# Layer 0's mixer in a two-layer transformer kernel: loads split and reordered, projections in two halves of tokens, gates folded into weights, two steps moved from VectorE to ScalarE

## The diff under test

Loads: x in two parts, the first modulation matrix in two, in another order. Layer norm: reciprocal roots for two tiles at a time. Modulation columns: the four of the first normalisation as the first job, the other twelve as one job after the first `front`. Projections: the first half of tokens waits for two turned groups, and `dt` comes after it; the time-step chain on VectorE lies between the convolutions of the two halves. Gate rows: inside chunks 0 and 1; `ga` and `norm_w` are multiplied into W_out, `gb` into sw2 and into the experts' outputs, so that the additions to x take one operation instead of two. `Xs`, the scaling by decay, and the copy of the turned output (`ygT`) run on ScalarE instead of VectorE; the copy of the experts' outputs runs on VectorE instead of ScalarE, with the gate in it. Waits on x follow the banks (`taken`) instead of semaphores of their own.

```diff
     jobs = [("modcol", 0)]
     jobs += [("hT", "mix", g) for g in range(NT // 2)]
-    jobs += [("dt",)]
     for n in range(2):
         jobs += [("xbc", n, m) for m in range(5)]
         jobs += [("z", i) for i in range(4 * n, 4 * n + 4)]
-    jobs += [("modcol", 1), ("modrow", 0), ("modrow", 1)]
+        jobs += [("dt",)] if n == 0 else []
     front = lambda c: [("xtok", c), ("misc", c), ("seg", c)]
-    jobs += front(0)
+    jobs += front(0) + [("modcol", 1)]
     for c in range(NT):
         jobs += [("yoff", c), ("ydiag", c), ("state", c)]
+        jobs += [("modrow", c)] if c < 2 else []
         jobs += [("ygT", c - 1)] if c else []
         jobs += front(c + 1) if c + 1 < NT else []
...
             sp.dma_start(vectors[:, :], vectors_d).then_inc(loaded["vectors"], 16)
-            sp.dma_start(x, x_d[0].rearrange("(i p) d -> p i d", p=P)).then_inc(loaded["x"], 16)
+            x_rows = x_d[0].rearrange("(i p) d -> p i d", p=P)
+            wmod0_rows = wmod0_d.rearrange("(k p) n -> p k n", p=P)
+            sp.dma_start(x[:, 0:4], x_rows[:, 0:4]).then_inc(loaded["x0"], 16)
+            sp.dma_start(wmod[:, 0, :, 0:512], wmod0_rows[:, :, 0:512]).then_inc(loaded["wmod0"], 16)
             sp.dma_start(consts[:, :], consts_d).then_inc(loaded["consts"], 16)
-            sp.dma_start(wmod[:, 0], wmod0_d.rearrange("(k p) n -> p k n", p=P)).then_inc(loaded["wmod0"], 16)
+            sp.dma_start(x[:, 4:NT], x_rows[:, 4:NT]).then_inc(loaded["x1"], 16)
             sp.dma_start(W_in, W_in_d.rearrange("(k p) n -> p k n", p=P)).then_inc(loaded["W_in"], 16)
+            sp.dma_start(wmod[:, 0, :, 512:1536], wmod0_rows[:, :, 512:1536]).then_inc(loaded["wmod0_rest"], 16)
             sp.dma_start(wmod[:, 1], wmod1_d.rearrange("(k p) n -> p k n", p=P)).then_inc(loaded["wmod1"], 16)
...
+            early_columns = (0, 128, 256, 384)
+            late_columns = (768, 896, 1024, 1152)
+
+            def mod_columns(job, parts):
+                ps = claim(job)
+                for j, (l, at) in enumerate(parts):
                     for k in range(KD):
                         last = mm(ps[:, j:j + 1], wmod[:, l, k, at:at + P],
                                   small[:, 2 * l + k:2 * l + k + 1], k == 0, k == KD - 1)
-                last.then_inc(is_filled(("modcol", l)), 1)
+                last.then_inc(is_filled(job), 1)
 
             pe.wait_ge(sc_ready, 1)
-            mod_columns(0)
+            pe.wait_ge(loaded["wmod0"], 16)
+            mod_columns(("modcol", 0), [(0, at) for at in early_columns])
+            pe.wait_ge(loaded["consts"], 16)
...
 
             pe.wait_ge(loaded["W_in"], 16)
-            for g in range(NT // 2):
-                taken(pe, ("hT", "mix", g))
-            ps = claim(("dt",))
-            for i in range(NT):
-                for k in range(KD):
-                    last = mm(ps[:, i * NH:(i + 1) * NH], hT_of(k, i),
-                              W_in[:, k, 1152:1156], k == 0, k == KD - 1)
-            last.then_inc(is_filled(("dt",)), 1)
             for n in range(2):
+                for g in range(2 * n, 2 * n + 2):
+                    taken(pe, ("hT", "mix", g))
                 for m in range(5):
...
-
-            mod_columns(1)
-            pe.wait_ge(scb_ready, 1)
-            for l in range(2):
+                if n == 0:
+                    for g in range(2, NT // 2):
+                        taken(pe, ("hT", "mix", g))
+                    ps = claim(("dt",))
+                    for i in range(NT):
+                        for k in range(KD):
+                            last = mm(ps[:, i * NH:(i + 1) * NH], hT_of(k, i),
+                                      W_in[:, k, 1152:1156], k == 0, k == KD - 1)
+                    last.then_inc(is_filled(("dt",)), 1)
+
+            def mod_rows(l):
                 ps = claim(("modrow", l))
                 for j, at in enumerate((512, 1280)):
                     for k in range(KD):
                         last = mm(ps[:, j * D:(j + 1) * D], sc_b[:, 2 * l + k, :],
                                   wmod[:, l, k, at:at + D], k == 0, k == KD - 1)
                 last.then_inc(is_filled(("modrow", l)), 1)
...
+                pe.wait_ge(wout_scaled, 1)
                 taken(pe, ("ygT", c))
...
-            pe.wait_ge(loaded["W_out"], 16)
             front(0)
+            pe.wait_ge(loaded["wmod0_rest"], 16)
+            pe.wait_ge(loaded["wmod1"], 16)
+            mod_columns(("modcol", 1), [(0, at) for at in late_columns] + [(1, at) for at in early_columns + late_columns])
+            pe.wait_ge(scb_ready, 1)
...
                 pe.wait_ge(mt_ready, c + 1)
-                pe.wait_ge(xdt_ready, 2 * c + 2)
+                pe.wait_ge(xdt_ready, 2 * c + 1)
...
                 pe.wait_ge(xs_ready, c + 1)
                 pe.wait_ge(misc_act, c + 1)
                 mm(ps[0:NS, :], B_tok[:, c % 2, :], Xs[:, c % 2].rearrange("p h d -> p (h d)")).then_inc(is_filled(("state", c)), 1)
+                if c < 2:
+                    mod_rows(c)
...
-
-
-            ac(small[:, 4:8], a_log, ACT.Exp).then_inc(a_exp, 1)
-            eng.wait_ge(dt_abs, 1)
-            ac(dtb[:, 2, :], dtb[:, 1, :], ACT.Exp, scale=-1.0).then_inc(dt_exp, 1)
+                if n == 0:
+                    ac(small[:, 4:8], a_log, ACT.Exp).then_inc(a_exp, 1)
+                    eng.wait_ge(dt_abs, 1)
+                    ac(dtb[:, 2, :], dtb[:, 1, :], ACT.Exp, scale=-1.0).then_inc(dt_exp, 1)
...
                 ac(B_tok[:, c % 2, :], bank(("misc", c))[:, 0:NS], ACT.Copy).then_inc(misc_act, 1)
                 if c:
-                    eng.wait_ge(xs_ready, c)
+                    eng.wait_ge(mt_ready, c)
                 landed(eng, ("seg", c))
                 ac(Lm, bank(("seg", c)).rearrange("p (h d) -> p h d", h=NH), ACT.Exp).then_inc(is_drained(("seg", c)), 1)
+                taken(eng, ("seg", c))
+                eng.wait_ge(xdt_ready, 2 * c + 1)
+                for h in range(NH):
+                    last = ac(Xs[:, c % 2, h, :], Xdt[:, c % 2, h, :], ACT.Copy, scale=Lm[:, h, P - 1:P])
+                last.then_inc(xs_ready, 1)
+
+            def mod_rows(l):
+                job = ("modrow", l)
+                landed(eng, job)
+                if l:
+                    eng.wait_ge(g_ready, l)
+                ac(g_row[:, l, :], bank(job), ACT.Copy)
+                ac(g_abs, bank(job), ACT.Abs).then_inc(is_drained(job), 1)
+
+            def turn_yg(c):
+                job = ("ygT", c)
+                landed(eng, job)
+                if c == 0:
+                    eng.wait_ge(zeroed, 16)
+                else:
+                    landed(eng, ("mixout", c - 1))
+                ac(ygT, bank(job).rearrange("p (k t) -> p k t", k=4), ACT.Copy).then_inc(is_drained(job), 1)
...
             for c in range(NT):
+                if c < 2:
+                    mod_rows(c)
+                if c:
+                    turn_yg(c - 1)
                 if c + 1 < NT:
...
                 if e + 1 < E:
                     expert_act(e + 1)
-                landed(eng, ("eout", e))
-                ac(oe[:, e, :], bank(("eout", e))[:, 0:D], ACT.Copy).then_inc(is_drained(("eout", e)), 1)
                 taken(eng, ("eout", e))
...
+            for g in range(NT // 2 + 1):
+                if 2 * g < NT:
+                    if g % 2 == 0:
+                        eng.wait_ge(loaded[f"x{g // 2}"], 16)
+                    stats("mix", 2 * g)
+                    stats("mix", 2 * g + 1)
+                if g:
+                    normalise("mix", 2 * g - 2, xn[:, 2 * g - 2, :])
+                    normalise("mix", 2 * g - 1, xn[:, 2 * g - 1, :])
+                if g == 2:
+                    mod_columns(("modcol", 0), mod_col[:, 0:4])
...
+            def time_steps():
+                job = ("dt",)
+                landed(eng, job)
+                tt(d3(0), bank(job)[:, 0:32].rearrange("p (i h) -> p i h", h=NH), bc8(dt_bias),
+                   ALU.add).then_inc(is_drained(job), 1)
+                taken(eng, job)
+                stt(dtb[:, 1, :], dtb[:, 0, :], -1.0, dtb[:, 0, :], ALU.mult, ALU.max).then_inc(dt_abs, 1)
 
...
 
-            for n in range(2):
-                for m in range(5):
-                    conv(n, m)
+            for m in range(5):
+                conv(0, m)
+            time_steps()
+            eng.wait_ge(loaded["consts"], 16)
...
             eng.wait_ge(a_exp, 1)
             stt(d3(10), d3(9), -1.0, bc8(small[:, 4:8]), ALU.mult, ALU.mult).then_inc(dt_ready, 1)
+            for m in range(5):
+                conv(1, m)
...
                 tt(MT[:, b], Lm, over_heads(Gm), ALU.mult).then_inc(mt_ready, 1)
-                eng.wait_ge(xdt_ready, 2 * c + 2)
-                tt(Xs[:, b], Xdt[:, b], Lm[:, :, P - 1].unsqueeze(2).to_broadcast([P, NH, P]), ALU.mult).then_inc(xs_ready, 1)
-
-            def turn_yg(c):
-
-                job = ("ygT", c)
-                landed(eng, job)
-                if c == 0:
```

(129 more changed lines are left out.)

4 lines of the change are left out of this document (removed).

## The program it belongs to

```python
mod = (_silu(L0_c) @ L0_wmod).reshape(L0_c.shape[0], 6, 1, -1)
sa, ca, ga, sb, cb, gb = (mod[:, 0], mod[:, 1], mod[:, 2], mod[:, 3], mod[:, 4], mod[:, 5])
ga = (2 * (ga >= 0) - 1) * jnp.maximum(jnp.abs(ga), 0.25)      # and gb alike
h = _layernorm(x, axis=-1) * (1 + ca) + sa
x = x + ga * _L0_attn_ref(h, ...)
h = _layernorm(x, axis=-1) * (1 + cb) + sb
x = x + gb * _L0_ffn_ref(h, ...)
...
# _L0_attn_ref: 4 heads of 128, state 64
z, xBC, dt = jnp.split(h @ W_in, [512, 512 + 640], axis=-1)
dt = jax.nn.softplus(dt + dt_bias)
xBC = jax.nn.silu(causal_dwconv(xBC, conv_w, conv_b))          # 4 taps
x, B, C = jnp.split(xBC, [512, 512 + 64], axis=-1)
y, _ = ssd(x * dt[..., None], -jnp.exp(A_log) * dt, B, C, 32)  # state space, by chunks
yg = (y + x * D) * jax.nn.silu(z)
return yg * rsqrt(mean(yg * yg) + eps) * norm_w @ W_out
...
# _L0_ffn_ref: one of 8 experts of 128 rows each, and a shared one
out = jnp.take(oe, ...) * (gate * keep)[:, None]
return out + silu(xt @ sw1) * (xt @ sw3) @ sw2
```

## Baseline

| of the kernel before | |
|---|---|
| time, median of 3 runs | 801.12 us (800.62 to 803.47) |
| profiled execution: its own time | 803.06 us |
| profiled execution: span, mean granted clock | 801.2 us, 0.936 |
| busy share of the span: TensorE, VectorE, ScalarE, GpSimd | 84%, 73%, 54%, 39% |
| busy from 90 to 140 us: TensorE, VectorE, ScalarE, GpSimd | 49.3, 44.7, 14.2, 35.3 us of 50 |
| granted clock: 20 to 30, 60 to 90, 90 to 140 us | 0.75; 0.83, 0.81, 0.85; 1.00 |
| modulation columns of layer 1: 32 instructions of TensorE from 61.38 us | 3.63 us |
| gate rows of both layers: 16 instructions of TensorE from 64.87 us | 5.39 us |
| router's logits begin on TensorE | 157.59 us |

### Profiler output for the unedited kernel

One profiled execution on the slowest core, in us unless ns is written; L12 is line 12 of the kernel. 1 busy time (PEld: TensorE's weight loads), 2 busy tenths in 40 slices (PEclk: granted clock), 3 DMA queues, 4 the chain that ended last, 5 costly groups with the idle time before them and its releaser, 6 DMA issues.

```text
span 801.2 us, 14828 instructions
## 1 busy us (share of the span) xinstructions
PE 675.2 (84%) x5108; PEld 484.8 (61%) x5108; DVE 584.2 (73%) x1226; ACT 436.0 (54%) x1187; POOL 310.1 (39%) x403
## 2 busy tenths in 40 slices
PE   4997999596983575868888989999998999999984
PEld 4646566456951343745656656766775776687763
DVE  4376789435836598777977877987987888897643
ACT  0472222113433566767567667578676686867611
POOL 3002576322038554553644543742733453230000
PEclk9898999778997598989999999999999999999997
DMA  9200260154436233333345455554475476567600
GB/s 349 107 1 1 65 225 1 54 170 130 138 112 204 57 86 80 63 75 66 75 93 86 81 109 93 103 116 100 107 129 109 109 132 139 117 137 149 139 12 7
DMA packets 218922, 82.66 MB, mean 103 GB/s; under 512 B 197121, under 2 KB 213605, under 8 KB 218848
## 3 DMA queue, kind: packets, MB, share of 16 engines
q1 hardware_dynamic: 216928, 78.61, 41.5%
q0 software_dynamic: 768, 2.06, 0.8%
q10 hardware_dynamic: 1152, 1.05, 0.4%
HBM read 29.30 MB, written 4.19 MB: 42 GB/s over the span
## 4 chain that ended last, share of the span: by engine, by line
PE 22%; DVE 15%; issue 8%; ACT 8%; DMA 6%; POOL 4%; SPq 2%; DVEq 0%; ACTq 0%; POOLq 0%
PE psum L630 21%; DMA arena<-arena 5%; DVE arena L1532 2%; ACT arena L1107 2%; DVE arena L1541 2%; SPq L600 2%; ACT arena L1118 2%; DVE arena L1586 2%; DVE arena L1596 1%; DVE arena L1549 1%; ACT route L1171 1%; POOL arena L1799 1%; POOL arena L1819 1%; ACT arena L1163 1%; POOL dtb L1824 1%
## 5 line engine op out<-in xcount | busy, mean ns | idle before, releaser
L630 PE MATMUL psum<-arena 128*128 128x128 f16 (+6 forms) x4600 | 623.1, 295 | 86.8 <-ACT arena L1107 19.7
L630 PEld LDWEIGHTS psum<-arena 128*128 128x128 f16 (+1 forms) x4600 | 424.7, 124 | 254.3 <-issue 96.8
L1118 ACT ACTIVATE arena<-arena 128x128 f16<-128x128 f32 (+7 forms) x128 | 99.4, 777 | 120.0 <-DVE arena L1537 98.3
L1541 DVE SCALAR_TENSOR_TENSOR arena<-arena 128x128 f16<-128x128 f32 (+7 forms) x128 | 114.2, 892 | 38.7 <-ACT arena L1118 37.6
L1532 DVE TENSOR_REDUCE arena<-psum 128x1 f32<-128x128 f32 (+7 forms) x128 | 95.1, 743 | 24.1 <-PE psum L630 24.1
L1107 ACT ACTIVATE arena<-psum,arena 128x128 f32<-128x128 f32 (+7 forms) x128 | 94.3, 736 | 13.5 <-DVE arena L1532 13.1
L1163 ACT ACTIVATE arena<-psum 128x128 f32<-128x128 f32 x160 | 41.6, 275 | 6.0 <-PE psum L630 6.0
L1824 POOL TENSOR_TENSOR dtb<-arena,route 128x512 f16<-128x512 f32 x21 | 25.1, 1196 | 50.1 <-ACT route L1171 50.1
L1697 POOL TENSOR_TENSOR arena<-arena,half_neg 128x4 f32<-128x4 f32 x40 | 41.2, 1029 | 3.3
L1819 POOL TENSOR_TENSOR arena<-arena 128x512 f32<-128x512 f32 x24 | 38.4, 1600 | 10.1 <-DVE arena L1586 9.7
L1695 POOL TENSOR_SCALAR ln_t<-ln_mv 128x1 f32<-128x1 f32 x32 | 6.1, 190 | 92.9 <-DVE ln_mv L1244 90.9
(11 more groups left out here) (194 smaller groups left out, 836.3 us busy)
## 6 DMA issues: line engine op xcount, KB each, us to landing
arena<-in_W SPq DMA_DIRECT2D x16, 352.0 KB, 7.8
arena<-in_wqkv SPq DMA_DIRECT2D x20, 256.0 KB, 2.8
arena<-in_wmod SPq DMA_DIRECT2D x2, 1536.0 KB, 12.1
arena<-arena SPq DMA_TRANSPOSE x134, 3.2
arena<-in_W SPq DMA_DIRECT2D x8, 256.0 KB, 3.9
arena<-in_wo SPq DMA_DIRECT2D x1, 2048.0 KB, 8.9
arena<-in_W_in SPq DMA_DIRECT2D x1, 1156.0 KB, 11.6
x<-in_x SPq DMA_DIRECT2D x1, 1024.0 KB, 5.8
```

The lines of the kernel that those rows point to most:

```text
L630: return nc.tensor.matmul(out, lhsT=lhsT, rhs=rhs, start=start, stop=stop)
L1118: ac(ph[:, n % 2, 0:keys(n)], pr[:, n % 2, 0:keys(n)], ACT.Copy, scale=rinv[:, n % 4:n % 4 + 1]).then_inc(p_hi, 1)
L1541: stt(ph[:, n % 2, keys(n):2 * keys(n)], pr[:, n % 2, 0:keys(n)], rinv[:, n % 4:n % 4 + 1], ph[:, n % 2, 0:keys(n)], ALU.mult, ALU.subtrac ...
```

## Expected

Up to layer 0's router, TensorE was taken as bound by loads and layer norm, then its own work, then VectorE. Head start net 12 to 13 us plus loop 3 to 4: 801 less 16 gives 785 us; 776 to 794 in 8 of 10.

## Timing with the edit

Faster: a run takes 1.5% less time than it did.

| kernel | median of its runs | lowest and highest | runs |
|---|---|---|---|
| before | 802.07 us | 800.62 to 803.47 | 4 |
| changed | 790.61 us | 785.82 to 793.52 | 4 |

The ratio is 0.9848 [0.9821, 0.9876]: 1.5% faster. The change cannot act directly beyond layer 0, so the two traces are compared at points that both pass, and the lead is read there.

A forecast was written before the change was run, and what follows sets the result against it.

The forecast's parts named there:

- the head start: Up to the chunk loop: first decay product 18 us earlier, less what the gate rows give back in chunks 0 and 1; net 12 to 13 us.
- Projections and time steps done 11 us earlier: Start of layer 0: first wide projection at about 15 us instead of 29, all projections plus time steps done at about 50 us.
- First decay product 18 us earlier: Between projections and loop: product at about 60 us instead of 78.40, with only 12 modulation columns, about 5.4 us of TensorE, ahead.
- 5.4 us given back by the gate rows in chunks 0 and 1: Chunks 0 and 1: the two gate-row products take 5.4 us of TensorE there, reducing the 18 us lead to net 12 to 13.
- partly hidden: Chunks 0 and 1: VectorE's gates and the scaling of W_out were expected to be partly hidden; no separate size given.
- 3 to 4 us from the loop for three operations fewer on VectorE: Chunk loop: VectorE loses operations of 681, 677 and 494 ns per chunk; period 8.3 us falls 0.5 us, over seven chunks.
- The other side named: Loop: ScalarE's narrow scalings, behind its exponential, delay each state product; period 2.5 us longer costs 20 us, giving 805 us; slower 0.03.
- 1 us saved behind the loop by one vector operation less per tile: Behind the loop: one vector operation less per tile saves about 1 us, about offset by expert outputs on VectorE.
- Experts' outputs on VectorE cost about 1 us: Experts, behind the loop: outputs on VectorE cost about as much as the roughly 1 us saved by fewer vector operations.

## Review

### Why the prediction was right, and where its steps were not

The forecast was 785 us with a range of 776 to 794; 790.6 was measured. Direction and range held, and the main cause stands: **the earlier start and the two operations per chunk moved from VectorE to ScalarE (the scaling by decay and the copy of the turned output) make the whole net gain.** With the start alone put back the kernel took 798.9 us, with the two operations alone put back on VectorE 795.2, with both put back 803.1, as long as before (ratio 1.0008 [0.9986, 1.0031]). In the traces the router's logits, which came 11.2 us earlier by the change, come 4.0 us later again without the start and 5.8 without the two moves. The other parts were not all undone one by one; together they come to nothing. The forecast gain of 16 us was about 5 too high since its largest term, the head start, of 12 to 13 us, was about twice what came (5.7), and two later terms were mis-sized in opposite directions and nearly cancelled. That part is luck.

- **Projections and time steps done 11 us earlier: mis-sized, 6.3.** The first wide projection did come at 16.1 us, near the 15 foreseen. But the time-step products were only moved behind the first half of the projections, not removed, and the forecast did not count them again in full: 15 us plus the 37.85 that the row of 104 products took before makes 53, and not the 50 that was forecast. The other 2 us are the start, 1.1 later than foreseen, and the row, which took 38.97. The wide projections started 13 us earlier, but 5.6 of these were only the time steps' place in the order; what counts is the start of the whole row, 16.08 instead of 23.53, and that is 7.45.
- **First decay product 18 us earlier: mis-sized, 10.4 (78.40 to 68.0).** The 4.7 us missing from the projections are one part. The other is the 12 columns, priced at 5.4 us by the 113 ns of a column product before; the 48 products took 8.72 us, 182 ns each, and TensorE was granted 0.50 from 60 to 70 us, 1.2 GHz instead of 2.4. The step that failed is to carry a duration over from a place at full clock (32 columns from 61.38 us before, granted 1.00) to one where the lower level came 1.7 us into the row. With the columns spread eight at a time among the wide projections they took 119 ns each at full clock. The decay product came only 2.4 us earlier for it: the projections then took 2.5 us longer, and the product waited 4.51 us for VectorE, which had waited for ScalarE. So the columns' time was in good part hidden behind a second chain that the prediction did not price. Why the level fell is not shown; with the columns spread it was 0.50 from 64 to 70 us too.
- **5.4 us given back by the gate rows in chunks 0 and 1: about right in size, 4.7, by luck in part.** The step from chunk 0's output to chunk 1's grew from 8.65 to 13.31 us. The forecast put it down to TensorE's two products. In the trace 2.2 us come on TensorE, with the first gate row and the lower clock, and 2.9 on VectorE, where the gates and the scaling of W_out, 78.45 to 83.41, stand right ahead of the output; 0.4 was saved in between. What was to be "partly hidden" lay on the path, and the second gate row is not seen to have cost anything: from chunk 1's output to chunk 2's it took 7.75 us, before 8.03.
- **3 to 4 us from the loop for three operations fewer on VectorE: right in kind, 2.6.** From chunk 1's output to chunk 7's the period fell from 8.38 to 7.96 us, by 0.42 where 0.5 was foreseen. From 90 to 140 us VectorE lost 9.3 us of busy time, but TensorE's own work of one chunk takes 7.91 us when nothing holds it up (92.90 to 100.81 in the trace of before), and that the loop has now nearly reached. The other side named, that ScalarE's narrow scalings lengthen the chunk's period by 2.5 us, did not happen: they took 1.28 us for four heads, with 0.60 for the turned output near the 1.7 us foreseen for ScalarE, and the period fell.
- **1 us saved behind the loop by one vector operation less per tile: mis-sized, 3.0.** What the term left out is the turned output. Before, VectorE wrote it behind its other work on chunk 7, and TensorE, with nothing left of the loop to do, waited 3.09 us for it; now ScalarE writes it, and the wait is 0.78. With the two operations put back on VectorE the wait was 2.63, and from chunk 7's output to the logits it took 18.1 us again, where the changed kernel took 15.2.
- **Experts' outputs on VectorE cost about 1 us: mis-sized, 2.6.** From the first expert product to the shared expert's second half it took 37.4 us instead of 34.8. Gating the outputs on VectorE closed a ring: ScalarE waits for the gated output before it prepares the next pieces of layer 1's attention weights, and VectorE waits for these pieces before it goes on. A turn took 5.8 us against 4.3, and TensorE was idle 1.28 and 1.59 us. With the copy put back on ScalarE the experts took 34.6 us. The term counted the operation, 0.41 us for an expert, and not whom it holds up.

So of 16 us, the points ahead of layer 1 show 8.55, which alone would make 793.5 us, just inside the range. The profiled span shows 10.8, and the medians 11.5. The rest lies in layer 1, whose own length went from 551 to 558 us over eight executions of kernels that share its work; it is not attributed. Scatter of single runs is not enough to explain it, since the medians lay 11.4 us apart once more when the changed kernel ran again beside the kernel before. Its cause stays open.

The Trainium skill says, in "TensorE: Matmul & The Clock Gate", Part 1: The HAM clock gate, that "the default state is throttled, and activity releases the throttle", and names two states, 1.2 and 2.4 GHz. The trace agrees on the two levels: stretches of 1 us within one level are granted 0.50 or 1.00. But TensorE was shown busy for all of the ten microseconds from 60 to 70 in which it was granted 0.50, so the busy share of a profile's row does not tell the level. The granted clock beside it does here, but not everywhere: with both parts put back it reads 1.00 from 30 to 34 us, while wide products came four in 2 us, and six in 2 us from 34 on.

### What to carry to other kernels

Price a moved operation at the place where it goes: what else its engine does there, at which clock, and who waits for it. Moving two operations per chunk off VectorE paid as much at the way out of the loop, once (2.9 us), as in the chunks ahead of it (2.9 us together), where TensorE's own work left little to gain. And work that only changes its place in a row must be counted again, at its new place, before a head start is written into the sum.

### What the runs showed of the hardware

The clock: with 48 one-column products in a row from 57.34 us the granted clock was 1.00 until 59 us and 0.50 from 59 to 72, with TensorE shown busy throughout. Beside the same products, eight at a time between wide ones, it was 1.00 from 30 to 40 us. In the kernel before, 32 of them in a row from 61.38 us ran at 1.00, and 0.50 came at 66 us, among the gate rows. With the columns spread, 0.50 came at 64 us, while TensorE stood idle. So no one kind of product goes with the fall in all three kernels, and its cause is not shown.

VectorE beside GpSimd: the same 128x512 product of two operands in SBUF took 0.69 us or 1.77, in one loop. Of the kernel before, VectorE and GpSimd, timelines:

```profile
93.86 0.69 DVE L1332 TENSOR_TENSOR arena<-arena 128x512 f32<-128x512 f32 x1 [1.02 <-ACT arena L1035]
101.77 1.77 DVE L1332 TENSOR_TENSOR arena<-arena 128x512 f32<-128x512 f32 x1 [0.96 <-ACT arena L1035]
```

```profile
94.76 1.53 POOL L1736 TENSOR_TENSOR arena<-arena 128x512 f32<-128x512 f32 x1
...
101.73 1.26 POOL L1736 TENSOR_TENSOR arena<-arena 128x512 f32<-128x512 f32 x1
```

The one from 101.77 began 0.04 us after GpSimd's product and ended 0.55 us after it. The one from 93.86 was done at 94.55, before GpSimd's product began. The changed kernel shows the same pair (1.77 from 103.81, beside 1.27 from 103.76). The Trainium skill, "SBUF — State Buffer", section "SBUF: two separate sides", says that such a pair of operations shares an exclusive lock, held for a whole instruction, and the later one fully blocks. The trace agrees: 1.77 us is the 1.22 that were left of GpSimd's product and 0.55 more, near the 0.69 that the operation takes alone. In these two chunks it did not hold TensorE up: its runs of 20 products took 5.04 and 5.06 us, with no idle time ahead.
